# Weight parts loaded in pairs, into seven double places of the ring instead of fourteen single ones

**Trace summary.** One profiled execution on the slowest core, in us unless ns is written; L12 is line 12 of the kernel. 1 busy time (PEld: TensorE's weight loads), 2 busy tenths in 40 slices (PEclk: granted clock), 3 DMA queues, 4 the chain that ended last, 5 costly groups with the idle time before them and its releaser, 6 DMA issues.

```text
span 249.5 us, 4313 instructions
## 1 busy us (share of the span) xinstructions
PE 227.9 (91%) x1864; PEld 129.4 (52%) x1864; DVE 75.8 (30%) x191; ACT 35.7 (14%) x86; POOL 24.4 (10%) x51
## 2 busy tenths in 40 slices
PE   0888999999999999795999998999899999999995
PEld 0544545445445444443777653444345665667873
DVE  4815152232232221424301035000324334113542
ACT  2011100200200210212231000000013343000012
POOL 2624111201201210002000000000000000000200
PEclk9999999999999999999799999999999999999999
DMA  7989999999999999999999999999999999100000
GB/s 247 419 326 426 421 421 421 424 424 421 422 418 423 424 421 424 424 421 423 426 421 419 415 421 423 424 417 421 399 416 421 424 420 414 65 4 0 3 0 32
DMA packets 13395, 88.14 MB, mean 353 GB/s; under 512 B 2112, under 2 KB 2752, under 8 KB 4800
## 3 DMA queue, kind: packets, MB, share of 16 engines
q1 hardware_dynamic: 12512, 87.20, 84.5%
q10 hardware_dynamic: 864, 0.66, 0.8%
HBM read 87.66 MB, written 0.20 MB: 352 GB/s over the span
## 4 chain that ended last, share of the span: by engine, by line
PE 76%; DMA 9%; DVE 5%; SPq 5%; issue 2%; ACT 1%; POOL 1%; DVEq 0%; ACTq 0%; POOLq 0%
PE ACC L402 60%; PE T L402 8%; DMA ring<-in_Wm 6%; SPq L294 4%; PE SM L402 4%; DMA ring<-in_ef 2%; PE T L429 2%; POOL pout L348 1%; DVE cols L965 1%; PE T L793 1%; DVE stat L940 1%; ACT cols L1308 0%; PE T L596 0%; PE T L799 0%; PE T L677 0%
## 5 line engine op out<-in xcount | busy, mean ns | idle before, releaser
L402 PE MATMUL ACC<-ring,cols 128*64 128x384 f32 (+3 forms) x576 | 62.6, 392 | 2.0 <-ACT cols L1308 0.8
L402 PEld LDWEIGHTS ACC<-ring,cols 128*64 128x64 f32 (+1 forms) x576 | 30.9, 128 | 27.8 <-issue 16.9
L402 PE MATMUL ACC<-ring,big 128*32 128x192 f32 (+1 forms) x336 | 32.2, 395 | 1.5 <-DVE big L1147 1.0
L402 PE MATMUL ACC<-ring,comb 128*64 128x384 f32 (+1 forms) x208 | 31.9, 456 | 0.0
L348 POOL TENSOR_TENSOR pout<-pin,nhalf 128x1 f32<-128x1 f32 x10 | 7.0, 705 | 191.9 <-DVE pin L949 159.5
L402 PE MATMUL ACC<-bias,ident 128*64 128x384 f32 (+4 forms) x142 | 25.5, 425 | 0.0
L402 PEld LDWEIGHTS ACC<-ring,big 128*32 128x32 f32 (+1 forms) x336 | 16.4, 121 | 16.3 <-issue 13.6
L402 PEld LDWEIGHTS ACC<-ring,comb 128*64 128x64 f32 x208 | 14.3, 137 | 14.5 <-issue 11.8
L402 PEld LDWEIGHTS ACC<-bias,ident 128*64 128x64 f32 (+2 forms) x142 | 9.5, 134 | 7.5 <-issue 5.8
L402 PE MATMUL ACC<-big,to_dst 128*64 128x384 f32 x64 | 12.3, 499 | 0.1
L1264 ACT ACTIVATE cols<-T 128x128 f32<-128x128 f32 x10 | 2.8, 278 | 64.0 <-PE T L429 57.9
(11 more groups left out here) (242 smaller groups left out, 223.8 us busy)
## 6 DMA issues: line engine op xcount, KB each, us to landing
ring<-in_fc SPq DMA_DIRECT2D x16, 1152.0 KB, 24.8
ring<-in_Wt SPq DMA_DIRECT2D x11, 1152.0 KB, 22.0
ring<-in_W1a SPq DMA_DIRECT2D x6, 1152.0 KB, 30.3
ring<-in_W1b SPq DMA_DIRECT2D x6, 1152.0 KB, 28.9
ring<-in_W SPq DMA_DIRECT2D x6, 1152.0 KB, 29.6
ring<-in_Wm SPq DMA_DIRECT2D x4, 1152.0 KB, 19.5
ring<-in_Wg SPq DMA_DIRECT2D x4, 1152.0 KB, 19.8
ring<-in_w SPq DMA_DIRECT2D x4, 768.0 KB, 26.9
```

What stands on the lines that cost most here:

```text
L402: return nc.tensor.matmul(o, lhsT, rhs, start=start, stop=stop)
```

**Timings so far.**

| what | before |
|---|---|
| median of 3 runs | 251.81 us |
| the profiled execution | 251.25 us, span 249.5 us |
| TensorE busy | 227.9 us, 91% |
| VectorE busy | 75.8 us, 30% |
| moved by the DMA engines | 88.14 MB, mean 353 GB/s |
| the loads' queue | 12512 packets, 87.20 MB |

**Reference program.**

```python
x = x + _L0_gnn_ref(_layernorm(x), edge_index, edge_attr_256, ...)
#   nodes = x @ Wn.T + bn;  edge_proj = edge_features @ We.T + be
#   3 times: agg = segment_sum(nodes[src] + nodes[dst] + edge_proj, dst)
#            h = relu(layernorm(concat(nodes, agg) @ W1[l].T + b1[l]));  nodes = h @ W2[l].T + b2[l] + nodes
#   attention of 8 heads (Wqkv, Wo), added to nodes
x = x + _L0_ffn_ref(_layernorm(x), ...)      # soft mixture: fc1, gelu, fc2 of 64 experts
x = x + _L1_gnn_ref(_layernorm(x), edge_index, edge_attr_32, node_type_6, ...)
#   h = x @ W_type[type of node];  m = relu(concat(h[row], h[col]) @ msg_W1 + b) @ msg_W2 + b
#   agg = segment_sum(m * edge_gate, col) -> agg_W1, relu, agg_W2;  h = (h + agg) @ out_W, layernorm
x = x + _L1_ffn_ref(_layernorm(x), ...)      # 8 experts, the best one for each node
```

**Change tried.** Parts of one weight are taken in pairs. A pair is one transfer with rows of 18432 bytes (16384 for `ef`) into one of seven places of twice the size; TensorE waits for the whole pair, and SyncE waits until the last part of the old pair is used. `We` has one part and takes a whole place. Pairs whose last part came by chunk come by chunk in both parts, so `Wt5` part 0 is now in chunks too. The loads of `encw` and `sww` still follow `Wm`.

```diff
-RING = 14
+RING = 7
...
-BY_CHUNK = [("Wt5", 1), ("Wm", 2), ("Wm", 3)]
+BY_CHUNK = [("Wt5", 0), ("Wt5", 1), ("Wm", 2), ("Wm", 3)]
 LOADS = load_order()
 LOAD = {part: k for k, part in enumerate(LOADS)}
+PAIRS = list(dict.fromkeys((name, part // 2) for name, part in LOADS))
+def parts_of(pair):
+    return [part for name, part in LOADS if (name, part // 2) == pair]
...
-        ring = sb("ring", [P, RING, SLOT])
+        ring = sb("ring", [P, RING, 2 * SLOT])
...
         def slot(name, part):
-            k = LOAD[name, part]
-            return ring[:, k % RING, 0:part_width(name)]
+            w = part_width(name)
+            return ring[:, PAIRS.index((name, part // 2)) % RING, part % 2 * w:(part % 2 + 1) * w]
...
-            for k, (name, part) in enumerate(LOADS):
+            for k, (name, pair) in enumerate(PAIRS):
                 if k >= RING:
-                    sp.wait_ge(ring_used, k - RING + 1)
+                    old = PAIRS[k - RING]
+                    sp.wait_ge(ring_used, used(old[0], parts_of(old)[-1]))
                 src = ins[name]
                 w = part_width(name)
-                if (name, part) in BY_CHUNK:
-                    for i in range(3):
...
-                    continue
-                sp.dma_start(slot(name, part), src[:, part * w:(part + 1) * w]).then_inc(arrived[k % RING], 16)
-                if (name, part) == ("Wn", 0):
+                parts = parts_of((name, pair))
+                if (name, parts[-1]) in BY_CHUNK:
+                    for part in parts:
+                        for i in range(3):
+                            cs = slice(i * D, (i + 1) * D)
+                            sp.dma_start(slot(name, part)[:, cs], src[:, part * w:(part + 1) * w][:, cs])\
+                                .then_inc(chunk_in[name, part][i], 16)
+                else:
+                    n = w * len(parts)
+                    sp.dma_start(ring[:, k % RING, 0:n], src[:, parts[0] * w:parts[0] * w + n]).then_inc(arrived[k % RING], 16)
+                if (name, pair) == ("Wm", 1):
...
+                if name == "Wn":
...
             def ready(name, part):
-                k = LOAD[name, part]
-                whole = [LOADS[m] not in BY_CHUNK for m in range(k % RING, k + 1, RING)]
+                k = PAIRS.index((name, part // 2))
+                whole = [(PAIRS[m][0], parts_of(PAIRS[m])[-1]) not in BY_CHUNK for m in range(k % RING, k + 1, RING)]
                 pe.wait_ge(arrived[k % RING], 16 * sum(whole))
```

More of the change, by code:

```diff
@@ L284, in _ @@
             sp.dma_start(x0[:, :], ins["x"]).then_inc(x_in, 16)
-            for k, (name, part) in enumerate(LOADS):
+            for k, (name, pair) in enumerate(PAIRS):
                 if k >= RING:
-                    sp.wait_ge(ring_used, k - RING + 1)
+                    old = PAIRS[k - RING]
+                    sp.wait_ge(ring_used, used(old[0], parts_of(old)[-1]))
                 src = ins[name]
                 w = part_width(name)
-                if (name, part) in BY_CHUNK:
-                    for i in range(3):
[L293 to L299, removed]
-                    continue
-                sp.dma_start(slot(name, part), src[:, part * w:(part + 1) * w]).then_inc(arrived[k % RING], 16)
-                if (name, part) == ("Wn", 0):
+                parts = parts_of((name, pair))
[9 more added lines that the diff above has]
+                if (name, pair) == ("Wm", 1):
+                    sp.dma_start(encw[:, :, :], ins["encw"].rearrange("p (i r) -> p i r", i=NI)).then_inc(encw_in, 16)
+                    sp.dma_start(sww[:, :], ins["sww"]).then_inc(sww_in, 16)
+                if name == "Wn":
                     sp.wait_ge(ew1_clear, 1)
```

**Effect.** Change in run time: +0.34%.

The changed kernel takes 252.87 us (median of 20 runs, 251.64 to 255.49) against 251.75 us (median of 20, 251.44 to 253.03): a ratio of 1.0034, 95% interval 1.0021 to 1.0046. It is slower, by about 0.9 us by the ratio and 1.1 us by the medians. The forecast was 1.8 us. The run of 255.49 us fell in the slow state of the chip and is not in the ratio.

The account below looks back on a forecast made before the run. The prediction took TensorE, busy 91% of the span, to set the end: a start 2.8 us later, less 1.0 us of waiting at `Wm`, gives plus 1.8 us, so 253.6 us, range 252.4 to 254.8.

Parts of the forecast that it names:

- The landing: At the start, both parts of `ef` in one transfer would all be there at about 10.1 us.
- The wait for `Wm`: Late, at the products of `Wm`: about 1.0 us is waiting, which a TensorE coming 2.8 us later doesn't have.
- the term of 2.8 us: At the start: the first edge sums begin 2.8 us later, and all that follows on the chain hangs on them.
- After the shift nobody waits for the stream: Half as many packets may speed the full stream a little, but nobody waits for it after the shift; no size given.
- No stall by coarse release: At the seven places: they fill later, but the tightest pair, last `fc2`, is released some 5 us early; no stall.

Follow-up runs that it names:

- changed, 2nd trace: The changed kernel run once more with no edit, for a second profiled execution: 252.91 us, ratio 1.0027 to the kernel before.

**Why the forecast had the direction and overshot the size.**

The forecast was a sum: the first edge sums start 2.8 us later, 1.0 us of that comes back late in the kernel, where TensorE no longer waits for the weight `Wm`, and the rest is carried to the end, plus 1.8 us. Measured were plus 1.1 us by the medians and 0.9 by the ratio.

**The main cause.** The slower time comes from TensorE's first work, the edge sums, which waited for both parts of `ef` where part 0 was enough. Put into the kernel before by itself, this one wait cost 1.5 us (253.33 against 251.79 us, ratio 1.0052, interval 1.0033 to 1.0071). Taken out of the changed kernel by itself, by loading `ef` in two transfers, it left 251.47 us (ratio 0.9982 to the kernel before, interval 0.9965 to 0.9999). The forecast named this cause.

**The landing was right.** It was put at 10.1 us; it was 9.79 and 10.06 in two traces of the changed kernel, against 7.24 and 7.63 in two of the kernel before.

**The wait for `Wm` was right.** The forecast took 1.0 us of waiting out of the products of `Wm` and said that a later TensorE would find all chunks landed. In both traces of the changed kernel these products took 7.96 us, against 8.97 and 8.98.

**The step that failed is the term of 2.8 us that was carried to `Wm` in full.** The forecast let a late start run on unless a later wait on a transfer takes it up, and knew of one such wait, at `Wm`. The starts, in us, and in brackets how much later than in the first trace of the kernel before:

| TensorE | before | changed | changed, 2nd trace | changed, `Wm` parts 0 and 1 split | before with the wait alone |
|---|---|---|---|---|---|
| first edge sums start | 7.38 | 9.93 (+2.55) | 10.19 (+2.81) | 10.31 (+2.93) | 10.69 (+3.31) |
| transposes of the edge terms | 18.83 | 20.63 (+1.80) | 21.93 (+3.10) | 21.79 (+2.96) | 22.29 (+3.46) |
| transposes of the soft weights | 121.90 | 123.42 (+1.52) | 125.03 (+3.13) | 124.97 (+3.07) | 125.47 (+3.57) |
| type products | 151.84 | 153.25 (+1.41) | 154.63 (+2.79) | 154.11 (+2.27) | 154.68 (+2.84) |
| products of `Wm` | 176.91 | 178.31 (+1.40) | 179.69 (+2.78) | 179.17 (+2.26) | 179.74 (+2.83) |
| first scatter, behind `Wm` | 188.31 | 188.70 (+0.39) | 190.07 (+1.76) | 189.64 (+1.33) | 190.12 (+1.81) |
| span | 249.5 | 249.9 (+0.4) | 251.3 (+1.8) | 250.9 (+1.4) | 251.3 (+1.8) |

In the three traces with the change (the three columns headed "changed") TensorE starts 2.76 us late on the mean and reaches `Wm` 2.15 us late. So the term was worth about 2.1 us, not 2.8. Less the 1.0 us at `Wm` that is 1.1 us, an estimate that fits the medians; the ratio gives 0.9, and the median spans (249.9 us before, 250.7 changed, 31 runs each) give 0.8. That one trace ends at the forecast's 1.8 us is chance: its first work was 0.3 us slower than before.

**Where the missing 0.6 us went.** Most of it, 0.4 us on the mean, came back in the soft mixture, between the transposes of the soft weights and the type products. There TensorE stands still twice in the kernel before, and the list of its waits on transfers doesn't show it. Its timeline in the kernel before, and then with `Wm` parts 0 and 1 split in the changed one:

```profile
128.86 2.55 PE L402 MATMUL ACC<-ring,cols 128*32 128x192 f32 x48
...
142.86 1.32 PE L402 MATMUL ACC<-ring,big 128*32 128x192 f32 x25 [0.48 <-issue]
```

```profile
131.93 2.13 PE L418 MATMUL ACC<-ring,cols 128*32 128x192 f32 x48
...
141.93 4.52 PE L418 MATMUL ACC<-ring,big 128*32 128x192 f32 x96
```

The first gap, 0.42 us, lies in the third block of fc1, the first product of the soft mixture (2.55 us instead of 2.13), ahead of its 39th record; the second, 0.48 us, ahead of the last 25 records of a block of fc2, its second product. A later TensorE waits less there. The first gap is 0.31 us in the first trace of the changed kernel and none in the other three with a late start; the second is 0.48, 0.56, none and 0.17 in the order of the table. The whole stretch takes 29.94 us before, and 29.83, 29.60, 29.14 and 29.21 us. What TensorE waits for there is not shown: the view says `issue`. Each of the eleven such gaps in the eight traces ends 1.2 to 1.5 us behind the end of a 16 KB transfer on the queue of instructions (q8), so a wait for its own code fits; no run tests it.

In the first trace of the changed kernel 0.75 us more is gone in the first 21 us: from the first edge sums to the transposes of the edge terms it takes 10.70 us instead of 11.45. There the records get short (from 634 to 380 ns) after 14 of the first 16 edge sums; in the other columns of the table all 16 are slow. Another 0.28 us of that trace is gone by the transposes of the soft weights.

**What one trace could not show** is which side sets the end. In the kernel before it is the stream: in both its traces the chain that ended last goes through the last chunk of `Wm`, which landed at 184.97 and 184.99 us, and the first scatter began at 188.31 and 188.33. Its spans lie close, 30 of 31 between 249.6 and 250.4 us. With the late start TensorE sets the end, and what varies at its start, less what the gaps take up, is carried through: spans of 249.7 to 251.3 us in 12 more runs of the changed kernel.

**"After the shift nobody waits for the stream" was true, and short of the point.** The forecast gave the wide rows no weight. With them the first pair of `Wm` landed about 2.3 us earlier: at about 177.4 with rows of 18432 bytes and at 179.68 with each pair as two transfers with rows of 9216, `ef` being split in both. With narrow rows TensorE waited 2.1 us for that pair and the kernel took 253.83 us (ratio 1.0077 to the kernel before), against 251.47 (0.9982). So waiting for whole pairs does cost time at a second place; the change pays for it with its own wide transfers. The Trainium skill ("DMA: Bandwidth & Descriptors", "Where 436 GB/s comes from") puts the ceiling of the ports into SBUF at 435 GB/s for a core. The traces agree that little was left: 421 to 424 before, mostly 423 to 435 after, with single slices of 436 and 439.

**"No stall by coarse release" holds for TensorE, and not for the stream.** The forecast counted some 5 us to spare at the tightest place, the last pair of `fc2`. There was nothing to spare. SyncE's timeline in the changed kernel, and the rates of its second trace:

```profile
128.02 0.33 SPq L308 DMA_DIRECT2D ring<-in_fc  x1
130.29 10.64 SPq L308 DMA_DIRECT2D ring<-in_Wt  x5
```

```profile
GB/s 258 420 322 431 434 425 427 422 434 431 437 422 425 423 426 437 425 433 422 428 325 413 440 428 428 428 390 432 409 428 423 431 422 308 0 4 0 3 0 31
```

SyncE issued the last pair of `fc2` at 128.02 us, when the first block of fc1 had been used (its products end at 127.96), and the next pair at 130.29, and the stream ran low: 348 and 313 GB/s in the two us from 129, and in the second trace 238, 277 and 129 GB/s in the three us from 129, where the kernel before moved 387 to 442. At 424 GB/s the second trace lost about 1.5 us of stream (an estimate). TensorE didn't wait for it: the list of its waits on transfers has `ef` alone, and in both traces of the changed kernel no stretch of the table from the transposes of the edge terms on is more than 0.03 us longer. That the stall cost nothing is luck as far as the forecast goes: in the second trace the pair of `Wm` landed at 178.5 us, and TensorE came at 179.69 because it was late.

**What to carry to other kernels.**

Larger transfers are for the middle of a stream: keep the first one that the busiest engine waits for as small as its first work allows, since most of what it loses there runs to the end. Where a transfer is merged, ask at each place whether the consumer is ahead of the stream or behind it; merged waiting costs only where it is ahead, and here 0.1 to 0.2 us of spare landing decided it. An engine that looks busy throughout can still have gaps that a late start fills: compare the time between fixed points of two traces, not only the list of waits. A difference of half a per cent needs the spread of both kernels and more than one trace of each: the first trace of the changed kernel showed 0.4 us, the second 1.8.

**What the runs showed of the hardware.**

With each pair as one transfer with rows of twice the width the same bytes went some 1 to 2% faster on a stream that was already full: most slices between 420 and 441 GB/s against 417 to 425 with two transfers for a pair, `ef` split and all else equal. Whether the width of the rows or the number of transfers does it is not shown.

The first matmuls vary from run to run. The records of the 32 edge-sum matmuls, one tile's view of `ring` (ns, least, median, most), first in the kernel before, then in the changed one:

```profile
L402 PE MATMUL ACC<-ring,to_dst x32: 379/532/686, 7.4 to 14.5; 128*64 128x256 f32 x32
```

```profile
L413 PE MATMUL ACC<-ring,to_dst x32: 379/406/686, 9.9 to 16.3; 128*64 128x256 f32 x32
```

The same shape takes up to 1.8 times as long at the start. The records get short where the trace's own record of the granted clock begins, with 1.00 (2.4 GHz): at 12.00 us in the kernel before, and at 12.94 and 15.59 in the two traces of the changed one. Ahead of that the trace has no record of the clock, and the 1.00 that the profile gives there rests on none; a lower clock fits, but is not shown. Why the fast stretch comes after less work in one execution than in another stays open.

The granted clock falls to 0.50 (1.2 GHz) once in the middle of every trace, behind a stretch in which TensorE is little busy. In the kernel before it is 0.50 from 118 to 121 us, and TensorE had been busy 1.09 of the 3.00 us ahead of that. In the trace with narrow rows it is 0.65 on the mean from 116 to 118, with TensorE busy 0.90 of 2.00 us, and 0.50 until 123; TensorE then came 1.2 us later to the transposes of the soft weights (123.11). It doesn't explain that kernel's time, since TensorE had to wait for the pair in any case.
